# A token tower with linear attention and routed experts: the counts' product and VectorE's normalisation move within the query stage

**Profiler page.** How to read it: one execution, slowest core, us unless ns; L and a number is a source line. 1 busy time by engine, 2 the same in 40 slices (tenths; PEclk the granted TensorE clock), 3 DMA queues, 4 the chain that set the end, 5 groups by cost and what they waited for, 6 DMA issues and landing times.

```text
span 446.6 us, 10183 instructions
## 1 busy us (share of the span) xinstructions
PE 407.4 (91%) x3110; PEld 371.5 (83%) x3111; DVE 241.2 (54%) x806; ACT 189.5 (42%) x442; POOL 195.8 (44%) x228
## 2 busy tenths in 40 slices
PE   7967899997899999999999889799999999999990
PEld 7855777785699898889887778799999999999990
DVE  1369678886656786786776784232332233233210
ACT  3256566675546346345444234134224323422300
POOL 7548878564334557566565525111221132122131
PEclk9989789999999999999999999899999999999996
DMA  6746111000079901001001123111111111111000
GB/s 124 25 116 80 15 12 13 0 1 2 11 202 268 299 5 37 28 9 40 19 22 37 47 65 117 57 57 38 35 40 36 30 55 55 36 38 57 23 25 0
DMA packets 28993, 24.26 MB, mean 54 GB/s; under 512 B 3487, under 2 KB 27091, under 8 KB 28962
## 3 DMA queue, kind: packets, MB, share of 16 engines
q1 hardware_dynamic: 24530, 16.33, 13.1%
q0 software_dynamic: 4432, 7.55, 8.6%
HBM read 15.81 MB, written 8.74 MB: 55 GB/s over the span
## 4 chain that ended last, share of the span: by engine, by line
PE 69%; DVE 15%; issue 4%; POOL 3%; DMA 2%; ACT 2%; SPq 1%; DVEq 1%; POOLq 0%; ACTq 0%
PE psum L1692 17%; PE psum L1662 11%; PE psum L1667 6%; PE psum L1551 5%; PE psum L1369 4%; PE psum L1572 4%; PE psum L1370 3%; PE psum L1406 3%; PE psum L1650 2%; DVE rmax L989 2%; PE psum L1531 2%; PE psum L1533 2%; PE psum L1532 2%; DVE cnt L1094 1%; POOL basin_all L497 1%
## 5 line engine op out<-in xcount | busy, mean ns | idle before, releaser
L639 POOL DMA_INDIRECT out<-ev_flat,oidx x39 | 37.9, 972 | 123.6 <-DVE ev_flat L1304 87.1
L1692 PE MATMUL psum<-w_all,s_flat 128*128 x468 | 80.6, 330 | 0.3 <-issue 0.3
L1692 PEld LDWEIGHTS psum<-w_all,s_flat 128*128 128x128 f32 x468 | 76.8, 193 | 0.8 <-issue 0.7
L823 ACT ACTIVATE s_flat<-psum 128x384 f32<-128x384 f32 x78 | 32.0, 496 | 100.0 <-PE psum L1667 100.0
L1304 DVE SCALAR_TENSOR_TENSOR ev_flat<-psum,ev_flat 128x192 f32<-128x192 f32 x39 | 16.3, 418 | 86.5 <-PE psum L1692 86.5
L1662 PE MATMUL psum<-ev_flat,wi_room 128*128 128x128 f32 x468 | 55.6, 275 | 0.8 <-ACT ev_flat L801 0.8
L1662 PEld LDWEIGHTS psum<-ev_flat,wi_room 128*128 128x128 f32 x468 | 54.8, 192 | 1.0 <-issue 1.0
L568 POOL DMA_INDIRECT slots<-row,slot x32 | 32.7, 1023 | 47.7 <-issue 33.5
L1551 PE MATMUL psum<-kv,features_sb 128*128 128x102 f32 (+1 forms) x320 | 39.5, 276 | 2.0 <-POOL features_sb L609 1.6
L1551 PEld LDWEIGHTS psum<-kv,features_sb 128*128 128x128 f32 x320 | 37.8, 192 | 3.4 <-POOL features_sb L609 1.7
L497 POOL DMA_INDIRECT basin_all<-in_L_tok_basin_coords,idx x32 | 31.5, 985 | 9.6 <-issue 8.5
(11 more groups left out here) (260 smaller groups left out, 818.3 us busy)
## 6 DMA issues: line engine op xcount, KB each, us to landing
w_all<-in_L_ffn_wo SPq DMA_DIRECT2D x8, 576.0 KB, 8.6
ev_flat<-slots SPq DMA_DIRECT2D x39, 102.0 KB, 2.0
w_all<-in_L_ffn_wi SPq DMA_DIRECT2D x16, 192.0 KB, 3.2
w_all<-in_L_ffn_wi SPq DMA_DIRECT2D x16, 96.0 KB, 3.3
slots<-blank SPq DMA_DIRECT2D x8, 102.0 KB, 2.2
slots<-blank SPq DMA_DIRECT2D x1, 714.0 KB, 4.8
out<-ev_flat,oidx POOLq DMA_INDIRECT x39, 2.3
basin_all<-in_L_tok_basin_coords,idx POOLq DMA_INDIRECT x32, 3.8
```

The source lines that it names most:

```text
L639: g.indirect_dma_start(out=out_rows, out_offset=bass.IndirectOffsetOnAxis(ap=oidx[u][:, 0:1], axis=0), in_=orow[u], in_offset=None, bounds ...
L823: a.activation(hid[u % 2][k].rearrange("p (g r) n -> p r g n", r=2)[:, r], bank(hb[k][r], DF // 2).rearrange("p (g n) -> p g n", n=P), ACT ...
L1692: ins = mm(bank(yb[k], D), lhsT=hid[u % 2][k][:, f, :], rhs=wo_all[:, bass.ds(e, 1), f, :].rearrange("p e n -> p (e n)"), start=f == 0, st ...
```

**Old kernel.**

| | before |
|---|---|
| time, median of 3 runs | 448.77 us (440.88 to 449.94) |
| profiled execution, time / span | 448.43 / 446.6 us |
| TensorE matmul busy | 407.4 us (91%) |
| TensorE weight load busy | 371.5 us (83%) |
| VectorE / ScalarE / GpSimd busy | 241.2 / 189.5 / 195.8 us |
| mean granted TensorE clock | 0.972 |
| query stage | about 120 to 257 us of the span |

**Task.**

```python
# x: (8, 512) token ids; basin_coords (32000, 64), proj_w (192, 64), norm_w (192)
emb = basin_coords[x] @ proj_w.T
h = emb / sqrt(mean(emb**2) + 1e-8) * norm_w            # 8 x 512 x 192
# attention with random features, 12 heads of 16, 44 features each
q, k, v = layernorm(h) @ W_qkv
q1, k1 = features(q), features(k)                       # exp(d - diag - stab) + 1e-4
kv = einsum('bhnm,bhnd->bhmd', k1, v); ksum = sum(k1, axis=2)
out = einsum('bhnm,bhmd->bhnd', q1, kv) / einsum('bhnm,bhm->bhn', q1, ksum)
h = h + out @ W_proj + b_proj
# feed-forward with 8 experts (192 -> 768 -> 192), top 1
x = layernorm(h); probs = softmax(x @ router_w); p, e = max(probs), argmax(probs)
priority = cumsum(onehot(e))                            # over the tokens of a batch position
combine = onehot(e) * (priority <= 256) * p
h = h + sum_e combine[:, e] * (relu(x @ wi[e]) @ wo[e])
```

**Change tried.** On TensorE the product of the counts (`earlier`) stands after the second of the four tiles, between the two pairs, and no longer after the first tile. On VectorE the first pair is normalised before the slots of the batch before are computed, and the second pair before the gate. The last step of VectorE (b = 7) keeps its order.

```diff
@@ step_b of VectorE
                 else:
+                    normalise(b, 0)
                     if prior:
                         route_slot(b - 1, 1 - u)
-                    normalise(b, 0)
+                    normalise(b, 1)
                     if prior:
                         gate(b - 1, 1 - u)
-                    normalise(b, 1)
                 if has(b, 2):
                     split_x(b + 2, u)
                 row_sums(b, u, 0)
@@ attend of TensorE
                 for jj in range(2):
                     j = 2 * pair + jj
-                    if j == 1 and has(b, -1):
+                    if j == 2 and has(b, -1):
                         earlier(b - 1)
                     for i in range(CH):
```

**After the run.** Run time went up by 2.9%.

The change makes the kernel slower: 457.01 us (median of 6 runs, 452.53 to 459.06) against 449.36 us for the kernel before (median of 6 runs, 440.88 to 455.33). The ratio is 1.029, with a 95% interval of 1.021 to 1.036. Executions of one kernel fall into a faster and a slower group, and every ratio here is taken from the faster ones alone, so this one lies above that of the two medians, 1.017. The profiled execution took 459.06 us, its span is 457.2 us.

A forecast was written before the change was run, and what follows sets the result against it. TensorE was taken to bound the query stage (17.34 us step); 0.3 us off the first routed step, four loops of 0.7 us added and little in the sixth gave 448.8 + 2.5, about 451.3 us, range 442.5 to 454.0.

The forecast's parts named there:

- the last step of the query stage: Last query step: VectorE's table and the row loads set the end; the features' further delay should fit into their slack.
- The loop in the steps: Query steps: late gate, GpSimd's sends and features, then TensorE close a loop of about 18.05 us, 0.7 longer than the step.
- the sixth: Sixth query step in the sum: little added, as it has no scaling between the features' parts.
- The counts' wait: TensorE before the product at L1582: the 0.17 us wait goes, with the weight load some 0.3 us of a step.
- The rival of the prediction: Sends land sooner or GpSimd has more slack: 0.3 us goes in six steps, 446.9 us; no separate chance given.

**Why the prediction was wrong, and where it was right.**

The prediction was 451.3 us, range 442.5 to 454.0; the kernel takes 457.0 us. The direction and the mechanism in the steps were right. The step that failed is the one on the last step of the query stage: VectorE's table and the row loads were said to set the end there, and "the features' further delay should fit into their slack". It was put at nothing and measured +4.38 us, as the delay left TensorE idle and its granted clock fell to 0.50. The loop in the steps was also sized too small, 2.8 us for 4.15.

**The main cause.** The gate was moved behind the normalisation of the second pair. With this alone the kernel took 457.8 us (ratio 1.031); with everything of the change but this it took 446.6 us (ratio 0.994), where the kernel before took 446.8 us. The gate starts GpSimd's four sends to DRAM, GpSimd waits for them to land before it adds epsilon to the next step's features, TensorE's attention needs these, and VectorE's second normalisation needs the attention. With the gate behind that normalisation a loop closes through VectorE, GpSimd, the transfers and TensorE. In the query stage this cost 8.14 us: -0.39 in its first step that routes a batch, +4.15 in the next five, +4.38 in the last.

**The loop in the steps: right in kind, somewhat too small.** The prediction put the loop at 18.05 us against the step of 17.34 us (a step is counted from one second pair's reciprocal to the next). Measured were 18.13, 18.34, 18.01, 18.26 and 18.01 us. The one of 18.01 us in the middle is made of 12.47 us from the gate's end to the end of the features' third part, 4.33 to the second reciprocal and 1.21 to the gate's end, where the prediction had 12.47, 4.4 and 1.2. With GpSimd's wait for the landing moved behind the features, and the gate still late, the step fell to 17.40 us, so it is this loop and not the gate's other followers on VectorE. The sum had four such steps of +0.7 us, 2.8 us, and little in the sixth. There were five, of +0.65 to +1.03 us, together 4.15 us. The sixth was the error of counting. It was left out because it has no scaling between the features' second and third part (0.6 us of GpSimd), but TensorE's attention starts behind the second part, which that does not bring forward; from the gate's end to the first send there also passed 0.3 us more. In two of the steps the landing was awaited for 1.1 to 1.2 us and not 0.7.

The Trainium skill's page "DMA: Bandwidth & Descriptors", section "Anatomy of one DMA — SWDGE (gpsimd) path", puts most of a transfer's fixed cost of about 2 us on the receipt of the write, not on its start. This trace agrees in size: in the six steps with a wait for the landing the features' first part started 2.7 to 3.1 us after the start of the last send, which itself keeps GpSimd for 0.97 us.

**The counts' wait: right.** The prediction took 0.3 us off the first step that routes a batch, as TensorE no longer waits for the counts. That step went from 17.36 to 16.97 us, -0.39. With the gate in its old place, and the product and the first pair in their new ones, the next five steps took 17.08 us on average, beside 17.32 before; the two moves were not tried apart.

**The last step: wrong, and worth 4.4 us.** The prediction saw that the features would come later there and set this against the slack behind VectorE's table and the row loads. It counted the delay and not what the delay does to TensorE's clock. TensorE idled 2.74 us ahead of the attention (1.27 us in the kernel before, with the clock unchanged at 1.00). Then the granted clock was 0.50, the 1.2 GHz level, and 20 product instructions took 4.51 us instead of 2.43. That is 4.2 us more for the 40, and the slack was used up: the expert stage's first normalisation had waited 1.40 us for its rows and now waited for none. The expert stage started 26.34 us after the second pair's reciprocal of the step before, and not 21.96 us, so 4.38 us later. When ten products of ones filled the idle stretch, the features came no earlier, the clock stayed at 1.00, the products took 2.42 us for 20, and the expert stage started after 23.52 us, 2.82 us earlier. That shows the clock's part.

The remaining 1.56 us are not the features' own delay, which by itself did fit: with the stretch filled, the expert stage's first normalisation again waited 1.27 us for its rows. They are VectorE's table, which decides what rows are loaded and came 1.56 us later (13.80 us after that reciprocal, and not 12.24). A small instruction ahead of it (L1075) took 1.60 us where it took 0.15 before the change, which is 1.45 of the 1.56, and ended within 0.1 us of GpSimd's addition to the state (L583), which follows the sends that the late gate delays. The prediction had the table where it was. That the addition held VectorE is read from the traces; no run tried it.

The Trainium skill's page "TensorE: Matmul & The Clock Gate", section "Part 1: The HAM clock gate (the "warmup" mystery)", says that the gate sets the clock by how busy TensorE has been lately, and that it has only these two levels. The trace agrees with it in this step: 1.00 until the idle stretch, 0.50 after it, and 1.00 with the stretch filled.

**The rival of the prediction did not come.** It had the sends landing sooner or more slack on GpSimd, and then 0.3 us off in six steps, 446.9 us (448.8 less 1.8 is 447.0). GpSimd had only 0.56 us of idle time left, at L601 (the power of the row statistics), and it was all used: that line had no wait after the change.

**The range.** It was made of one sum and the scatter of the old kernel, 442.5 to 454.0 us, and had no room for an idle TensorE turning into a slow one. Its lower end is called the old kernel's lowest time plus the loss, which would be 440.9 + 2.5 = 443.4 us, and its upper end has no working. With the 8.14 us that the three middle stretches show, the sum would have been 448.8 + 8.1 = 456.9 us, beside 457.0 measured. The medians of all six executions of each kernel differ by 7.7 us, which these 8.1 us account for. The ratio of 1.029 would be some 13 us of 443, and the rest was not found in the query stage. The profiles point to the setup and the key stage: the kernel with the gate put back had them done 8.3 us earlier in its profiled execution than the kernel before, 440.4 us against 448.4, and its query stage was only 0.75 us shorter. The kernel before had executions near 441 us, the changed one none below 452.5, though the changed kernel with the added products of ones had two of 444.7 and 447.7 us. Why the changed kernel met an early end of the setup in none of six runs was not tried, so no more than the 8.1 us is shown to be the change's.

**What to carry to other kernels.**

A small instruction that releases a long chain on another engine (here 0.18 us on VectorE, behind which come four transfers, their landing and GpSimd's passes over the features) is placed by that chain, not by its own length: follow it through the landing and into the next step, add up the loop, and compare it with the step. When a move makes TensorE wait some microseconds for another engine, price the products behind the wait at both levels of the clock, as the slack here did not cover 40 product instructions at half clock, 4.2 us more. And where such a wait can't be avoided, cheap products that fill it were worth 2.8 us here.

**What the runs showed of the hardware that was not expected.**

- The clock can also fall behind short waits. With the gate alone moved, one of the middle steps had waits of 0.74 and 0.26 us a little apart, and the 30 product instructions behind them took 5.17 us in place of about 3.5; the granted clock was 0.50 from 183 to 186 us of the span and 1.00 from 186 us on. A step with waits of 0.81 and 0.22 us went the same way. In the changed kernel, waits of 1.02 and 0.26 us and of 1.07 and 0.20 us in like places kept 1.00, and so did the last step's wait of 1.64 us with the gate put back. Behind last-step waits of 2.15, 2.74 and 2.79 us the clock was lower each time. The same idle time thus does not always give the same clock.
- An instruction of VectorE on 128 x 4 elements (L1075 in the last step) took 1.60 or 1.61 us in all four profiles with the late gate, 0.15 us in the kernel before and 0.49 us with the gate put back. In all four it was under way when GpSimd's last send ended and its addition (L583) began, and it ended within 0.1 us of that addition; in the kernel before it started 0.2 us after the addition's end.
- In the setup the same products can take nearly twice as long in one execution as in another, with the clock column at 1.00 in both. Eight instructions at L1336 took 1.91 us in the kernel before and 1.04 us with the gate put back; step 0's second reciprocal came at 132.80 and 124.46 us. TensorE's timelines, the kernel before first:

```profile
8.58 1.91 PE L1336 MATMUL psum<-gt,wqkv 96*96 96x128 f32 x8
```

```profile
6.38 1.04 PE L1336 MATMUL psum<-gt,wqkv 96*96 96x128 f32 x8
```

A factor near two looks like the lower level of the clock, but this was not tried. It is the largest difference that I found between executions of nearly equal kernels, and it is why the experiments are compared by stretches of the query stage.
